# Layer 1 mixture of experts: joined expert columns, gates applied before the down product

### Which function is being tuned?

```python
logits = h @ gate_w.T
scores = jax.nn.softmax(logits.astype(jnp.float32), axis=-1)
topk_w, topk_idx = jax.lax.top_k(scores, K)          # K = 6
cw = cw.at[jnp.arange(T)[:, None], topk_idx].add(topk_w)
for e in range(E):                                   # E = 16, MOE_D = 176, D = 256
    g = h @ w_gate[e].T
    u = h @ w_up[e].T
    out = jax.nn.silu(g) * u @ w_down[e].T
    y = y + cw[:, e:e + 1].astype(x.dtype) * out
```

### What was edited?

The 16 x 176 = 2816 hidden columns of all experts are laid end to end and cut into 22 chunks of 128, so that a chunk can hold columns of two experts. The gates, split in high and low, are transposed on TensorE into rows [32 x tokens]; for each chunk, one matmul with a 0/1 selector spreads them to the chunk's 128 hidden columns, and VectorE multiplies hf by them in a second instruction, ahead of the split into hh and hl. The down products of all chunks are summed in two PSUM banks (one for 128 tokens), and x is added once at the end. Gate and up products run four chunks ahead of the down product, the gates two. The first down product now comes behind the gates.

```diff
-    c.rings = {"L0": MoeWeights(c, "L0", 8, 2), "L1": MoeWeights(c, "L1", 24, 5),
+    c.rings = {"L0": MoeWeights(c, "L0", 8, 2), "L1": MoeWeights(c, "L1", 22, 5),
                "L3": MoeWeights(c, "L3", 17, 6)}
...
+    c.gate_sel = c.sb("gate_sel", [32, 176])
...
+def joined_moe(c, name, inp, E, TOP, after):
...
+    U = ring.pieces
+    LOOK, NEXT = 4, 2
+    SG, HF, SETS, GU = 4, 6, 3, 4
+    DVE_FIRST, POOL_FIRST, DVE_LAST = (5,), (6, 7), (8,)
+    following = NextAttention(c, after)
...
+        parts = sb("parts", [P, B, 2 * E], F32R)
+        rows = sb("rows", [2 * E, T], F32R)
+        sel = sb("sel", [2 * E, U * P], F32R)
+        sg = [sb(f"sg{p}", [P, T]) for p in range(SG)]
+        hf = [sb(f"hf{p}", [P, T]) for p in range(HF)]
+        hh = [sb(f"hh{p}", [P, T], F32R) for p in range(SETS)]
+        hl = [sb(f"hl{p}", [P, T], F32R) for p in range(SETS)]
+        psGU = [ps(f"psGU{p}", [P, 2, T]) for p in range(GU)]
+        psY = [ps(f"psY{t}", [P, 2, DM]) for t in range(B)]
+        psKV = [ps(f"psKV{b}", [P, 2, DM]) for b in range(B)]
+        turned = [psGU[GU - B + b][:, 0, :] for b in range(B)]
...
+        gates = [psKV[b][:, 0, :] for b in range(B)]
...
+                def gate_up(u):
+                    pe.wait_ge(ring.s_hi, u + 1)
+                    pe.wait_ge(ring.s_lo, u + 1)
+                    wait(pe, s_h, u - GU + 1)
+                    bank = psGU[u % GU]
+                    parts_ = [(k, a, b) for a, b in ((c.wh, xh), (c.wl, xh), (c.wh, xl)) for k in range(KC)]
+                    order = [(half, j) for half in range(2) for j in range(3 * KC)]
+                    if u == 0:
+                        pe.wait_ge(inp.s_xh, B)
+                        order = [(half, j) for js in (range(2 * KC), range(2 * KC, 3 * KC)) for half in range(2) for j in js]
+                    for n, (half, j) in enumerate(order):
+                        if u == 0 and n == 4 * KC:
+                            pe.wait_ge(inp.s_xl, B)
+                        k, a, b = parts_[j]
+                        last = mm(bank[:, half, :], unit_w(a, u, (half * KC + k) * P, P), b[:, k, :],
+                                  start=n == 0 if u == 0 else j == 0, stop=j == len(parts_) - 1, skip_group_check=u == 0)
+                    last.then_inc(s_u, 1)
+                def turn_gates():
+                    pe.wait_ge(s_cw, 1)
+                    pe.wait_ge(s_lc, 1)
+                    for b in range(B):
+                        last = nc.tensor.transpose(psY[0][0:2 * E, 0, b * P:(b + 1) * P], parts[:, b, :].bitcast(F32), c.ident[:])
+                    last.then_inc(s_ct, 1)
+                def spread_gates(u):
+                    pe.wait_ge(s_rows, 1)
+                    if u == 0:
+                        pe.wait_ge(s_sel, 1)
+                    wait(pe, following.s_vc, min(u + 1, B))
+                    wait(pe, s_hs, u - 1)
+                    mm(gates[u % 2], sel[:, u * P:(u + 1) * P], rows[:], start=True, stop=True).then_inc(s_g, 1)
+                def down(u):
+                    if u == 0:
+                        pe.wait_ge(s_lc, B)
+                    pe.wait_ge(s_hh, u + 1)
+                    pe.wait_ge(s_hl, u + 1)
+                    passes = ((hh, c.wh), (hl, c.wh), (hh, c.wl))
+                    for t in range(B):
+                        for k, (a, b) in enumerate(passes):
+                            last = mm(psY[t][:, 0, :], a[u % SETS][:, t * P:(t + 1) * P], unit_w(b, u, 2 * KC * P, DM),
+                                      start=u == k == 0, stop=u == U - 1 and k == 2, skip_group_check=True)
+                        if u == U - 1:
+                            last.then_inc(s_end, 1)
+                    if u < U - 1:
+                        last.then_inc(s_y, 1)
+                gate_up(0)
+                route()
+                gate_up(1)
+                gate_up(2)
+                following.pe_K(pe, psKV[1], 1)
+                for b in range(B):
+                    following.pe_V(pe, psKV[b], b)
+                turn_gates()
+                gate_up(3)
+                for u in range(NEXT):
+                    spread_gates(u)
+                for u in range(U):
+                    if u + LOOK < U:
+                        gate_up(u + LOOK)
+                    if u + NEXT < U:
+                        spread_gates(u + NEXT)
+                    down(u)
+                c.pe_keep_clock(psGU[U % GU][:].rearrange("p b d -> p (b d)"), 5)
...
+                def low(j):
+                    wait(dve, ring.s_lo, j)
+                    ring.low(dve, v, j)
+                def hidden(u):
+                    wait(dve, s_u, u + 1)
+                    wait(dve, s_sg, u + 1)
+                    wait(dve, s_hl, u - HF + 1)
+                    v.tensor_tensor(hf[u % HF][:], sg[u % SG][:], psGU[u % GU][:, 1, :], ALU.mult).then_inc(s_h, 1)
+                def gated(u):
+                    wait(dve, s_g, u + 1)
+                    wait(dve, s_h, u + 1)
+                    a = hf[u % HF][:]
+                    v.tensor_tensor(a, a, gates[u % 2], ALU.mult).then_inc(s_hs, 1)
...
+                for j in DVE_FIRST:
+                    low(j)
+                dve.wait_ge(s_lc, B)
+                link(v.tensor_reduce(col[:], lg[:], AX.X, ALU.max))
+                v.tensor_tensor(tmp[:], lg[:], bc(col[:], 2, E), ALU.subtract).then_inc(s_d, 1)
+                dve.wait_ge(s_e, 1)
+                link(v.tensor_reduce(col[:], key[:], AX.X, ALU.add))
+                link(v.reciprocal(col[:], col[:]))
+                link(v.tensor_tensor(val[:], key[:], bc(col[:], 2, E), ALU.mult))
+                ranks(val)
+                link(v.tensor_tensor(cw[:], val[:], rank[:], ALU.mult))
+                link(v.tensor_copy(parts[:, :, 0:E], cw[:]))
+                v.tensor_tensor(parts[:, :, E:], cw[:], parts[:, :, 0:E].bitcast(F32), ALU.subtract).then_inc(s_cw, 1)
+                for u in range(LOOK - 1):
+                    hidden(u)
+                gated(0)
+                hidden(LOOK - 1)
+                gated(1)
+                for j in DVE_LAST:
+                    low(j)
+                for u in range(U):
+                    if u + LOOK < U:
+                        hidden(u + LOOK)
+                    if u + NEXT < U:
+                        gated(u + NEXT)
+                    if 9 <= u + 7 < U:
+                        low(u + 7)
+                    if u == 3:
+                        rt.dve_reduce(dve)
+                    if u == 5:
+                        rt.dve_fill(dve)
+                for t in range(B):
+                    dve.wait_ge(s_end, t + 1)
+                    xb = c.x[:, t, :]
+                    v.tensor_tensor(xb, xb, psY[t][:, 0, :], ALU.add).then_inc(s_x, 1)
+            @block.gpsimd
+            def _(pool):
+                nc.gpsimd.memset(cmp_[:], 0.0).then_inc(s_z, 1)
+                for b in late:
+                    inp.pool_rstd(pool, b)
+                pool.wait_ge(c.s_late, c.n_late)
+                nc.gpsimd.tensor_copy(sel[:].rearrange("p (g i) -> p g i", i=16), bc(c.gate_sel[:], 2, 16)).then_inc(s_sel, 1)
+                for j in POOL_FIRST:
+                    pool.wait_ge(ring.s_lo, j)
+                    ring.pool_low(pool, j)
+                def low(u):
+                    pool.wait_ge(s_hh, u + 1)
+                    wait(pool, s_y, u - SETS + 1)
+                    nc.gpsimd.tensor_tensor(hl[u % SETS][:], hf[u % HF][:], hh[u % SETS][:].bitcast(F32),
+                                            ALU.subtract).then_inc(s_hl, 1)
+                for u in range(NEXT):
+                    low(u)
+                for u in range(U):
+                    if u + NEXT < U:
+                        low(u + NEXT)
+                    if u in (8, 10):
+                        kr.pool_rotate(pool, (u - 8) // 2)
+                    if u in (12, 14):
+                        following.sh.pool_ones(pool, (u - 12) // 2)
+                c.pool_clear(pool)
+            @block.scalar
+            def _(act):
+                for b in range(B):
+                    inp.act_high(act, b, turned[b])
+                    if b not in late:
+                        inp.act_exact(act, b, turned[b])
+                for b in late:
+                    inp.act_exact(act, b, turned[b])
+                ring.act_high(act, 5)
+                following.act_K(act, psKV[0], 0)
+                for b in range(B):
+                    act.wait_ge(s_lg, b + 1)
+                    nc.scalar.copy(lg[:, b, :], logits[b]).then_inc(s_lc, 1)
+                act.wait_ge(s_d, 1)
+                nc.scalar.activation(key[:], tmp[:], ACT.Exp).then_inc(s_e, 1)
+                def silu(u):
+                    act.wait_ge(s_u, u + 1)
+                    wait(act, s_h, u - SG + 1)
+                    nc.scalar.activation(sg[u % SG][:], psGU[u % GU][:, 0, :], ACT.Silu).then_inc(s_sg, 1)
+                def high(u):
```

(154 more changed lines are left out.)

### What does the profiler show before the change?

How to read it: one execution, slowest core, us unless ns; L and a number is a source line. 1 busy time by engine, 2 the same in 40 slices (tenths; PEclk the granted TensorE clock), 3 DMA queues, 4 the chain that set the end, 5 groups by cost and what they waited for, 6 DMA issues and landing times. The chain is left out here.

```text
span 345.4 us, 7092 instructions; the slowest of 8 cores (343.0 to 345.4 us)
## 1 busy us (share of the span) xinstructions
PE 309.9 (90%) x2488; PEld 246.3 (71%) x2506; DVE 262.0 (76%) x568; ACT 176.5 (51%) x390; POOL 174.0 (50%) x177
## 2 busy tenths in 40 slices
PE   8987899999979978989898989789989899899994
PEld 3566799886878746749798879456665566479994
DVE  3798888893599589965599995666788767469976
ACT  2566576652554557727756534125452355445631
POOL 1299704361353569011425965589724750166850
PEclk9999999999999999999999999999999999999999
DMA  7957503485000191034254000380000000360000
GB/s 166 292 195 225 150 2 105 171 163 121 1 0 3 30 321 76 3 96 180 73 203 139 1 2 0 120 292 2 3 3 0 2 2 2 108 257 2 1 2 30
DMA packets 12094, 30.60 MB, mean 89 GB/s; under 512 B 4118, under 2 KB 7963, under 8 KB 10140
## 3 DMA queue, kind: packets, MB, share of 16 engines
q1 hardware_dynamic: 12060, 30.16, 27.8%
HBM read 29.89 MB, written 0.26 MB: 87 GB/s over the span
## 5 line engine op out<-in xcount | busy, mean ns | idle before, releaser
L129 DVE TENSOR_TENSOR moe_wl<-moe_raw,moe_wh 128x768 fp32r<-128x768 f32 x39 | 42.9, 1106 | 8.0 <-ACT moe_wh L121 8.0
L121 ACT CAST moe_wh<-moe_raw 128x768 fp32r<-128x768 f32 x47 | 39.1, 839 | 6.4 <-PE L1moe_psY L2474 6.4
L2398 POOL TENSOR_TENSOR L1moe_hl<-L1moe_hf,L1moe_hh 128x256 fp32r<-128x256 f32 (+1 forms) x24 | 20.2, 843 | 30.9 <-ACT L1moe_hh L2777 30.3
L1528 ACT ACTIVATE L_pT<-L_psE 128x1024 f32<-128x1024 f32 x20 | 20.5, 1024 | 27.7 <-PE L_psE L1492 27.7
L1507 DVE TENSOR_REDUCE L_mxp<-L_psS 128x8 f32<-128x1024 f32 (+2 forms) x24 | 24.7, 1040 | 6.1 <-PE L_psS L1483 5.9
L547 POOL TENSOR_TENSOR moe_wl<-moe_raw,moe_wh 128x1024 fp32r<-128x1024 f32 x9 | 21.5, 2384 | 9.2 <-ACT moe_wh L537 8.5
L2458 PE MATMUL L1moe_psGU<-L1in_xh,moe_wh 128*128 128x256 f32 (+1 forms) x96 | 20.0, 290 | 4.1 <-issue 2.7
L537 POOL CAST moe_wh<-moe_raw 128x1024 fp32r<-128x1024 f32 x9 | 11.6, 1295 | 19.9 <-PE l_psY L704 19.9
L129 POOL TENSOR_TENSOR moe_wl<-moe_raw,moe_wh 128x768 fp32r<-128x768 f32 x10 | 18.4, 1845 | 2.8 <-DVE L3moe_hl L2398 2.5
L2458 PE MATMUL L1moe_psGU<-L1in_xh,moe_wl 128*128 128x256 f32 (+1 forms) x96 | 19.1, 280 | 0.0
L2458 PE MATMUL L1moe_psGU<-L1in_xl,moe_wh 128*128 128x256 f32 (+1 forms) x96 | 18.9, 280 | 0.0
(11 more groups left out here) (485 smaller groups left out, 1045.8 us busy)
## 6 DMA issues: line engine op xcount, KB each, us to landing
moe_raw<-in_L_pack SPq DMA_DIRECT2D x15, 1152.0 KB, 7.9
moe_raw<-in_L_attn SPq DMA_DIRECT2D x12, 512.0 KB, 7.1
moe_raw<-in_L_pack SPq DMA_DIRECT2D x2, 768.0 KB, 5.4
x<-in_x SPq DMA_DIRECT2D x1, 256.0 KB, 3.4
w_L1q<-in_L_xattn_Wq SPq DMA_DIRECT2D x1, 256.0 KB
w_L1d<-in_L_xattn_Wkv_dca SPq DMA_DIRECT2D x1, 256.0 KB
w_L1o<-in_L_xattn_Wo SPq DMA_DIRECT2D x1, 256.0 KB
w_L2q<-in_L_xattn_Wq SPq DMA_DIRECT2D x1, 256.0 KB
```

What stands on the lines that cost most here:

```text
L121: copy(self.c.wh[:, s], self.c.raw[:, s]).then_inc(self.s_hi, 1)
L129: ops.tensor_tensor(self.c.wl[:, s], self.c.raw[:, s], self.c.wh[:, s].bitcast(F32), ALU.subtract).then_inc(self.s_lo, 1)
L1528: nc.scalar.activation(pT[m % 2][:], psE[:], ACT.Exp, scale=SCALE).then_inc(s_ex, 1)
L2398: ops.tensor_tensor(hl[u % SETS][ch][0:rows, :], hf[m % NB][0:rows, :], hh[u % SETS][ch][0:rows, :].bitcast(F32), ALU.subtract).then_inc(s ...
```

### What were the times without the change?

| what | value |
|---|---|
| time, median of 2 runs (346.59 to 346.61) | 346.6 us |
| the profiled execution: its own time, its span on the slowest core (2) | 347.15 us, 345.4 us |
| spans of the 8 cores | 343.0 to 345.4 us |
| mean granted TensorE clock of the cores | 0.997 to 1.000 |
| busy over the span: TensorE, VectorE, ScalarE, GpSimd | 90%, 76%, 51%, 50% |
| first and last start of a down matmul of layer 1 | 166.6, 216.4 us |
| stage 165 to 170 us: TensorE, VectorE, GpSimd busy | 3.62, 2.94, 3.32 us of 5 |
| stage 180 to 190 us: TensorE, VectorE, ScalarE, GpSimd busy | 8.68, 9.38, 6.23, 4.71 us of 10 |
| stage 190 to 200 us: the same | 9.03, 9.39, 5.21, 9.33 us of 10 |
| stage 200 to 210 us: the same | 9.04, 8.80, 2.94, 4.60 us of 10 |

### Faster or slower?

Change in run time: +2.3%.

| | time, median | ratio to before |
|---|---|---|
| before | 346.9 us (10 runs, 346.6 to 348.7) | |
| after | 355.6 us (11 runs, 351.6 to 356.7) | 1.023 (95% interval 1.0196 to 1.0265) |

The change makes the kernel 2.3% slower: about 8 us by the ratio, 8.7 us by the two medians. An execution can fall into a slower state of the chip, in which the cores of one die show a lower granted clock; the ratios and their intervals are of executions outside it. The forecast was 342.0 us, in a range of 338.5 to 346.0 us. The profiled execution took 355.81 us, and its slowest core, core 0, has a span of 353.7 us.

The account below looks back on a forecast made before the run. TensorE and VectorE were taken to bound layer 1's experts together, with TensorE setting the pace afterwards. Gains of 4.5 us (down products) and 1 us (last adds), less 1 us at the start, gave 342.0 us, range 338.5 to 346.0 us.

Parts of the forecast that it names:

- The start: Layer 1's experts: first down product still near 166.6 us, with five chunks done instead of six; 0.5 to 1.5 us lost.
- the gate chain: Ahead of the first down product: rank chain of 2.3 us, softmax, transposes, a copy by a crowded ScalarE, spreading.
- The chunk: In each chunk TensorE needs 19 x 0.12 = 2.3 us against VectorE's 2.1 us, so TensorE sets the pace.
- all 418 matmuls at 0.12 us: TensorE's work in layer 1's experts: 264 + 132 + 22 spreading matmuls take 50.2 us, against 51.8 us before.
- the stretch of down products: From the first down product on: 356 matmuls, 42.7 us, plus 3 us of waits, against 50 us; 4.5 us gained.
- the rank chain: Part of making the gates, now ahead of the first down product: 2.3 us.
- The scaled adds that crowded VectorE: VectorE loses 32 scaled adds (15.2 us) for 22 gate products (9.1 us) and two adds.
- waits left in the chunks: TensorE's waits go, the larger gain; 3 us of waits allowed from the first down product on.
- What follows the last down product: The adds after the last down product shrink by about 1 us.
- The way to the other side: Longer chain per chunk and the gates' start: TensorE waits 0.4 us in each of 22 chunks, 3 us at start; 348 us.
- slower by over 2%: Outcome for the whole kernel, given a chance of 0.05; within 2% had 0.73, faster by over 2% 0.22.

### Why was the prediction wrong?

It said 342.0 us, 5 us faster; the kernel became 8.7 us slower, 355.6 against 346.9 us. It missed the sign. Two terms of its sum were wrong.

**The start: the main cause.** The main cause of the measured loss is that GpSimd's work held up VectorE, and with it TensorE, ahead of the first down product, and that TensorE's clock then fell. The prediction put the first down product at its old time, with 0.5 to 1.5 us lost because the gates now come ahead of it. It counted the length of the gate chain (comparisons, softmax, transposes) and ScalarE's queue, but not what GpSimd does beside it. The changed kernel has GpSimd cast a selector of 32 x 2816 elements (2.52 us) exactly when VectorE normalises x, and make two weight low parts (3.74 us) exactly when VectorE finishes the gates. VectorE's instruction then stands until GpSimd's ends: the normalisation took 2.59 us instead of 0.41, and two instructions over 32 columns 1.56 and 1.67 us instead of 0.18. TensorE waited 2.1 and 1.9 us for them. On some cores its granted clock then fell to half (1.2 GHz), on the slowest one for some 3 us behind the first wait and for the 9 us from 166 to 175 us behind the second. The first down product started at 168.5 to 173.8 us, instead of 164.1 to 166.6. The waits alone are the smaller part: a core that kept the full clock had the same two waits, 4.0 us, and became 3.7 us longer; the slowest core became 8.8 us longer, and it sets the time.

This was shown by moving that work and changing nothing else: the cast placed behind the input's low part, and the weight low parts of pieces 5 to 7 made by VectorE behind the gates (5 stood ahead of them, where VectorE had idle time behind it; 6 and 7 were GpSimd's). The clock stayed full on all cores through this stage, the first down product started at 164.4 to 166.2 us, and the kernel took 346.88 us, 0.9987 of the kernel before instead of 1.023. These collisions, with the clock, are 2.4% or some 8.5 us, as much as the whole measured loss. It agrees with the trace: against the kernel before, nearly all of the loss lies ahead of the first down product (7.7 us of 8.8 on the slowest core), and 1.1 us in and behind the down products. The cast alone, put into the kernel before, cost 0.95%, 3.3 us, and the clock fell there too on four of eight cores. With the cast alone moved (and two instructions of the gate chain rewritten, which freed nothing), the fall behind the first wait was gone on all eight cores, and a later one, from 165 to 170 us, stood on all of them. That the start as ordered would hold the old time was right, even cautious; that the engines beside the chain are harmless was wrong.

The Trainium skill, "SBUF — State Buffer", section "Who interferes with whom", says that VectorE and GpSimd share a pair of ports, that copies, casts and tensor_scalar can run in a mode in which whichever engine issues first has the pair for its whole instruction while the other is blocked, and that a VectorE instruction with two SBUF inputs contends with GpSimd's reads too. The traces agree: over 32 columns a tensor_scalar took 1.56 us, a cast 1.67 us and a tensor_tensor 1.74 us while GpSimd ran, and each 0.18 or 0.19 us while it did not. They add that scalar_tensor_tensor waits the same way (1.56 us).

**The chunk: where the expected gain went.** The prediction costed all 418 matmuls at 0.12 us, the 22 that spread the gates among them, and took the stretch of down products from 50 us to 45.7 us. It measured 49.7 us. The spreading matmuls have 32 rows and nearly all stand alone between matmuls of 128 rows; such a one costs about 0.5 us, not 0.12, since the starts around it are 0.21, 0.30 and 0.23 us apart. A chunk takes 2.63 us instead of 2.24. Of the 22, 19 stand in the stretch, and 19 x 0.39 = 7.4 us ate the gain. With the same matmul padded by zeros to 128 rows a chunk takes 2.25 us, the stretch is 45.0 us, and the kernel takes 348.6 us, 0.999 of the kernel before. The stretch is 4.7 us of that gain of 2.4%; the rest, some 3.6 us, went with a shorter fall of the slowest core's clock, and why is open. The cost lies in the change of rows, not in the number of matmuls, nor in the narrow matmul itself: two spreading matmuls one behind the other cost the same 0.39 us extra once, for both. So either of the two causes, taken away alone, brings the kernel back to the time of before: one is the loss, the other the gain that should have paid for it. The kernel before had the hint: its first 48-row matmuls start 0.21 us after the last full one, but only once in a unit and with 12 of them in a row.

The Trainium skill, "TensorEngine Tiling (Array Packing)", section "Key Properties", says that changing the tiling mode drains TensorE. By that rule the gap would stand on both sides of a 32-row matmul and vanish at 128 rows; the trace agrees (0.21 and 0.30 us, and 0.12 us at 128 rows).

**What held.** The gate chain's own length was right: with GpSimd's work moved away from it, the rank chain took 2.3 us as forecast. The scaled adds that crowded VectorE went away: on core 2 it was busy 94% from 180 to 200 us before, and 86 and 64% in the two halves of that stretch now. TensorE has next to no waits left in the chunks (0.2 us on core 2). What follows the last down product is 0.6 us shorter on core 2 (forecast: 1 us). With both causes removed the kernel takes 342.84 us, ratio 0.9864, which is 4.7 us less than before: the idea was worth what was forecast, and the two causes hid it. That this total is so near the forecast is partly luck: the stretch of down products shrank by 2.9 us on core 2, not 4.5, and the first down product came some 0.6 us earlier in the mean of the eight cores, not 1 us later. The two causes do not quite add (2.4% each, 3.7% together). One reason is that at the faster chunk TensorE waits 3.6 us for GpSimd's low part of the hidden values.

The way to the other side that the prediction named (0.4 us more in each chunk and 3 us at the start, 348 us) had the sizes nearly right, but with the wrong reasons: it took them for waits in a longer chain, and left out that the clock of a core can fall after a wait. Its sum was low as well. Work of 42.7 us with 22 x 0.4 us is 51.5 us, 1.5 us more than the old stretch; with 3 us at the start and 1 us gained at the end that gives about 350 us. And it gave this side, slower by over 2%, a chance of only 0.05.

### What carries over to other kernels?

When a step moves onto the critical path, look at what GpSimd runs during it: a VectorE instruction of 0.2 us there can take nearly as long as GpSimd's whole instruction (1.56 to 1.74 us beside one of some 1.9 us), and moving GpSimd's work by a few microseconds was worth 2.4% here. A lone matmul with few rows between full ones is not cheap; pad it with zeros to 128 rows, or put several behind one another, so that the rows change seldom. TensorE's two waits of 2 us at the start of this stage cost more than their length on the cores whose clock fell after them, and it is the slowest of eight cores that counts.

### What did the runs show of the hardware that was not expected?

- A matmul of 32 rows x 256 columns between 128-row ones cost about 0.5 us; the same with 128 rows cost 0.12 us. Two such matmuls in a row cost 0.63 us together, so the extra 0.39 us came once.
- A VectorE instruction over 32 columns took 1.56 to 1.74 us beside a GpSimd instruction, in four forms: tensor_scalar, cast, tensor_tensor and scalar_tensor_tensor. A tensor_reduce that ran into the start of GpSimd's low part kept the 0.69 us that it took without it. A VectorE instruction over 32 columns that started just as the first of GpSimd's two low parts had ended took 0.19 us.
- With the same program and the same waits of 2.1 and 1.9 us, core 1 kept the full clock and core 0 had half of it for 9 us. What decides this between cores was not tried.
